# Block transposes that write in runs, and a layer that carries the permuted order of d and n

## The chip, the cores and the metric

The kernel runs on one core of one Trainium2 chip. The metric is the device time of one execution in microseconds (us); several runs are taken and their median is compared.

## The reference, cut to what matters

Two layers follow each other on x of shape (32, 64, 256); every batch row b has its own condition vector of 64 numbers.

```python
# layer 0: a gated feed-forward block with quantised second weight
scale = cond @ norm_w.T + 1.0
h = x * (scale[:, None, :] * rsqrt(mean(x * x) + EPS))
val, gate = split(h @ up_w.T)                       # 2 x 1024 columns
h = val * gelu(gate)
x = act_quant(h) @ weight_quant(down_w).T + x
# layer 1: an adapter whose weights a hypernetwork makes, one pair for each b
Wd_b = Wd + 0.1 * (cond @ Wdd.T + bdd).reshape(B, 128, 256)    # (b, n, d)
Wu_b = Wu + 0.1 * (cond @ Wdu.T + bdu).reshape(B, 256, 128)    # (b, d, n)
down = relu(einsum('bld,bnd->bln', x, Wd_b) + bd)
out = x + einsum('bln,bdn->bld', down, Wu_b) + bu
```

Wdd and Wdu have 32768 rows of 64 numbers each (8 MB each); they are most of what is read from memory. The order in which the 256 d and the 128 n are summed is free, as long as both factors of a product have the same one. Everything is float32, except for the quantised operands.

## The kernel before, in words

The 2048 rows of x are cut into 16 tiles t of 128 rows (two batch rows each). A first stage loads and splits the weights. Then comes a loop of 16 tiles, in which layer 0 of tile t and one sixteenth of the hypernetwork run side by side. A last stage does layer 1 for all tiles. Each engine has its own hand-written order of work, and semaphores join them.

In tile t TensorE does, in this order: `up(t,0)` (12 matmuls of 512 columns), `generate_d(t)` (L814: 8 products, which the trace counts as 16 matmuls), the transposes of x1(t-2) (L833) and of the normalised x(t+1) (L765), `up(t,1)`, `generate_u(t)` (L825, 16 matmuls), and `down(t-1)` (L801). `generate_d` and `generate_u` write the same PSUM bank `gen_ps`: `generate_u(t)` waits until VectorE has moved the result of `generate_d(t)` out (`weights_d`, L576, into `WdT`), and `generate_d(t+1)` waits for `weights_u(t)` (L584, into `WuT`).

VectorE does in tile t: `hidden(t,0)` (L594, which needs ScalarE's gelu, L399), `weights_d(t)`, `hT_scale(t+1)` (L540), `hT_low(t+1)` (L550, which needs ScalarE's L393), `transpose_d(t+1)` (L561, two instructions), `hidden(t,1)`, the row maximum and its step (L672, L675, L678), `weights_u(t)`, `quantised(t)` (L651, which needs ScalarE's L411), `residual(t-1)` (L599 and L605, into `x1`), and `transpose_u(t+1)` (L571, two instructions). The block transposes (32 by 32) are there because the raw weights arrive with (d, n) rows along partitions and the 64 condition numbers along the free axis, while TensorE needs the condition numbers along partitions. A DMA brings rows r = 0..7 (Wdd) or 0..3 (Wdu) of one partition side by side; the block transpose turns a block's 32 partitions l into 32 columns. The destination is written in the order in which d = 8 l + r (or n = 4 l + r) counts up:

```python
src = nat_d[:, u, :].rearrange("p (q r k h) -> p k q r h", k=HH, h=32, q=ND // G)
dst = tr_d[:, k, :, :].rearrange("p q (l r) -> p q r l", l=32)
```

So consecutive elements that VectorE writes lie 8 elements (32 bytes) apart in `tr_d` and 4 elements (16 bytes) in `tr_u`. GpSimd normalises x (L319) and adds `bu` to x1 (`add_bu`, L326). SyncE issues all loads but one, the quantised tiles' DMA transposes (L288) and the stores, in one order; `load_d(t+2)` and `load_u(t+2)` are issued in tile t. Before the loop VectorE also adds `bdd` and `bdu` to `Wd` and `Wu` (L640, L641), and TensorE transposes the sums (L751, L753).

In the last stage, for each tile: `l1_down` (L885), ScalarE's `copy_dn` (L478), a transpose (L895), ScalarE's `relu` with the bias `bd` (L484), `l1_up` (L904), VectorE's `finish` (L699), and a store.

Of the kernel before, what the change touches and what calls it, by code (L numbers as in the profile page):

```python
# [5 lines left out]
def build_program(nc, x, cond, norm_w, up_w, down_w, Wd, bd, Wu, bu, Wdd, bdd, Wdu, bdu, out):  # L6
# [8 lines left out]
    ALU, ACT, AX = mybir.AluOpType, mybir.ActivationFunctionType, mybir.AxisListType  # L15

    P = 128
    B, L, D = x.shape
    H = cond.shape[1]
    F = down_w.shape[1]  # L20
    N = Wd.shape[0]
    T = B * L // P
    BT = P // L
    KD = D // P
# [4 lines left out]
    HH = H // 32  # L29
    ND = N // T  # L30
    NU = D // T
    EPS, DELTA_SCALE, QMAX = 1e-6, 0.1, 127.0
    ROUND = 1.5 * 2.0 ** 23
    assert (P, B, L, D, H, F, N) == (128, 32, 64, 256, 64, 1024, 128)
# [4 lines left out]
    wdd_v = Wdd.rearrange("(c q p r) h -> c p q (r h)", q=ND // G, p=P, r=D // 32)  # L39

    wdu_v = Wdu.rearrange("(c q p r) h -> c p q (r h)", q=NU // G, p=P, r=N // 32)

    ctx = ExitStack()
    with ctx:
# [10 lines left out]
        ident = sb("ident", [P, P])  # L55
        ident16 = sb("ident16", [P, P], bf16)
        ones = sb("ones", [P, P])
        x_sb = sb("x_sb", [P, T * D])
        x1b = x_sb
# [10 lines left out]
        tr_d = sb("tr_d", [P, HH, ND // G, D])  # L70
        tr_u = sb("tr_u", [P, HH, NU // G, N])
# [7 lines left out]
        bd_sb = sb("bd_sb", [P, 1])  # L79
        bu_sb = sb("bu_sb", [P, D])  # L80
# [21 lines left out]
        ystep = [sb(f"ystep{u}", [P, 1]) for u in range(2)]  # L102
        x1 = [sb(f"x1_{u}", [P, D]) for u in range(2)]
        dnc = [sb(f"dnc{u}", [P, N]) for u in range(2)]
# [5 lines left out]
        wd_nat = hidr[:, 0:D]  # L110
        bdd_nat = hidr[:, D:2 * D]
        wu_nat = hidr[:, 2 * D:3 * D].rearrange("p (k n) -> p k n", n=N)
        bdu_nat = hidr[:, 3 * D:4 * D].rearrange("p (k n) -> p k n", n=N)
# [7 lines left out]
        y_ps = pb("y_ps", [P, 512])  # L121
# [4 lines left out]
        base_ps = y_ps  # L126
# [4 lines left out]
        dn_ps = [val_ps[0], gate_ps[0]]  # L131
# [6 lines left out]
        s_bias_in = sem("s_bias_in")  # L138
# [29 lines left out]
        s_base = sem("s_base")  # L168
# [72 lines left out]
        @block.sync  # L241
        def _(sp):
            def load_d(c, u):
                if not early(c, 2):
                    sp.wait_ge(s_tr_d, c - 1)
                sp.dma_start(nat_d[:, u, :].rearrange("p (q m) -> p q m", q=ND // G),
                             wdd_v[c]).then_inc(s_wdd_in[u], 16)

            def load_u(c, u):
                if not early(c, 2):  # L250
                    sp.wait_ge(s_tr_u, c - 1)
                sp.dma_start(nat_u[:, u, :].rearrange("p (q m) -> p q m", q=NU // G),
                             wdu_v[c]).then_inc(s_wdu_in[u], 16)

            x_v = x_sb[:, :].rearrange("p (t d) -> p t d", d=D)

            up_v = up_w.rearrange("(g c j p) d -> c p g j d", p=P, c=CH, j=UPG)
            up_nat_v = up_nat.rearrange("p (g c j) d -> p c g j d", c=CH, j=UPG)

            def load_x(g):  # L260
                sp.dma_start(x_v[:, XG[g]:XG[g + 1], :], x_rows[:, XG[g]:XG[g + 1], :]).then_inc(s_x_in[g], 16)

            load_x(0)
            sp.dma_start(norm_sb[:, :, :], norm_w.rearrange("(k p) h -> p k h", p=P)).then_inc(s_norm_in, 16)
            for g in range(2):
                sp.dma_start(up_nat_v[:, 0, g], up_v[0][:, g]).then_inc(s_up_in[0], 16)
            load_d(0, 0)
            load_u(0, 0)
            for g in range(2):
                sp.dma_start(up_nat_v[:, 1, g], up_v[1][:, g]).then_inc(s_up_in[1], 16)  # L270
            sp.dma_start(wd_nat[:, :], Wd).then_inc(s_base_in, 16)
            sp.dma_start(bdd_nat[:, :], bdd.rearrange("(n d) -> n d", d=D)).then_inc(s_base_in, 16)
            sp.dma_start(wu_nat[:, :, :], Wu.rearrange("(k p) n -> p k n", p=P)).then_inc(s_base_in, 16)
            sp.dma_start(bdu_nat[:, :, :], bdu.rearrange("(k p n) -> p k n", p=P, n=N)).then_inc(s_base_in, 16)
            load_x(1)
            load_d(1, 1)
            sp.dma_start(down_nat[:, :, :], down_w.rearrange("(k p) f -> p k f", p=P)).then_inc(s_down_in, 16)
            load_u(1, 1)
            load_x(2)
            sp.dma_start(bd_sb[:, :], bd[:, None]).then_inc(s_bias_in, 16)  # L280
            sp.dma_start(bu_sb[:, :], bu[None, :].to_broadcast((P, D))).then_inc(s_bias_in, 16)

            def transpose_q(t, u):


                sp.wait_ge(s_down_in, 16)
                sp.wait_ge(s_q, t + 1)
                sp.dma_start_transpose(qT[u][:, :, :], q16[u][:, :]).then_inc(s_qT[u], 16)  # L288

            def tile(t, u):  # L290
                if not early(t, 1):
                    transpose_q(t - 1, 1 - u)
                if has_chunk(t + 2):
                    load_d(t + 2, u)
                    load_u(t + 2, u)

            over_tiles(sp, tile)
            transpose_q(T - 1, 1)
            for t in range(T):
                sp.wait_ge(s_fin, t + 1)  # L300
                sp.dma_start(out_rows[:, t, :], x1b[:, t * D:t * D + D]).then_inc(s_out, 16)
            sp.wait_ge(s_out, 16 * T)

        @block.gpsimd
        def _(pool):
# [15 lines left out]

            def add_bu(t, u):

                pool.wait_ge(s_bias_in, 16 * 2)
                pool.wait_ge(s_x1, t + 1)
                nc.gpsimd.tensor_tensor(x1b[:, bass.ds(t * D, D)], x1[u][:, :], bu_sb[:, :],  # L326
                                        ALU.add).then_inc(s_x1b, 1)

            def tile(t, u):
# [37 lines left out]
        def _(act):  # L367
# [106 lines left out]
            def copy_dn(t, u):  # L474
                act.wait_ge(s_dn_ps, t + 1)
                if not early(t, 2):
                    act.wait_ge(s_dnT_ps, t - 1)
                nc.scalar.activation(dnc[u][:, :], dn_ps[u][:, 0:N], ACT.Copy).then_inc(s_dnc, 1)  # L478

            def relu(t, u):  # L480
                act.wait_ge(s_dnT_ps, t + 1)
# [1 line left out]
                    act.wait_ge(s_up_ps, t - 1)  # L483
                nc.scalar.activation(dn[u][:, :], dnT_ps[:, 0:P], ACT.Relu, bias=bd_sb[:, :]).then_inc(s_dn, 1)  # L484

            act.wait_ge(s_bias_in, 16 * 2)
            head = LAG + 3
            for t in range(head):
                copy_dn(t, t % 2)
# [15 lines left out]
        def _(dve):  # L505
# [47 lines left out]
            def transpose_d(c, u, loads):  # L553

                dve.wait_ge(s_wdd_in[u], 16 * loads)
                if not early(c, 1):
                    dve.wait_ge(s_gd_ps, c)
                for k in range(HH):
                    src = nat_d[:, u, :].rearrange("p (q r k h) -> p k q r h", k=HH, h=32, q=ND // G)
                    dst = tr_d[:, k, :, :].rearrange("p q (l r) -> p q r l", l=32)  # L560
                    last = nc.vector.transpose(dst, src[:, k])  # L561
                last.then_inc(s_tr_d, 1)

            def transpose_u(c, u, loads):
                dve.wait_ge(s_wdu_in[u], 16 * loads)
                if not early(c, 1):
                    dve.wait_ge(s_gu_ps, c)
                for k in range(HH):
                    src = nat_u[:, u, :].rearrange("p (q r k h) -> p k q r h", k=HH, h=32, q=NU // G)
                    dst = tr_u[:, k, :, :].rearrange("p q (l r) -> p q r l", l=32)  # L570
                    last = nc.vector.transpose(dst, src[:, k])  # L571
                last.then_inc(s_tr_u, 1)

# [23 lines left out]
            def residual(t, u):  # L597

                nc.vector.tensor_tensor(ystep[u][:, :], step[u][:, :], wmean[:, :], ALU.mult).then_inc(s_ystep, 1)  # L599
                dve.wait_ge(s_ystep, t + 1)  # L600
                dve.wait_ge(s_y, t + 1)
                if not early(t, 2):
                    dve.wait_ge(s_x1T_ps, t - 1)
                    dve.wait_ge(s_x1b, t - 1)
                nc.vector.scalar_tensor_tensor(x1[u][:, :], y_ps[:, 0:D], ystep[u][:, :],  # L605
                                               x_sb[:, bass.ds(t * D, D)], ALU.mult, ALU.add).then_inc(s_x1, 1)

            def low_part(k):

# [27 lines left out]
            transpose_u(0, 0, 1)  # L637

            dve.wait_ge(s_base_in, 16 * 4)
            nc.vector.scalar_tensor_tensor(wd_nat, bdd_nat, DELTA_SCALE, wd_nat, ALU.mult, ALU.add)  # L640
            nc.vector.scalar_tensor_tensor(wu_nat, bdu_nat, DELTA_SCALE, wu_nat, ALU.mult, ALU.add).then_inc(s_base, 1)  # L641
            for k in range(UPN // 2, UPN):
                low_part(k)

# [68 lines left out]
        def _(pe):  # L713
# [32 lines left out]
            def transpose_base():  # L746

                pe.wait_ge(s_base, 1)
                pe.wait_ge(s_scale, 1)
                for k in range(KD):  # L750
                    nc.tensor.transpose(base_ps[:, k * N:k * N + N], wd_nat[:, k * P:k * P + P], ident[:, :])  # L751
                for k in range(KD):
                    last = nc.tensor.transpose(base_ps[:, KD * N + k * P:KD * N + k * P + P], wu_nat[:, k, :],  # L753
                                               ident[:, :])
                last.then_inc(s_baseT_ps, 1)

            def transpose_x(t, u):
# [189 lines left out]
```

## Time and profile before

| | |
|---|---|
| median of 3 runs | 227.62 us (226.98 to 227.7) |
| span of the profiled execution, first to last instruction | 226.0 us |
| TensorE busy | 210.6 us, 93% of the span |
| VectorE busy | 184.7 us, 82% |
| ScalarE / GpSimd busy | 77.2 us / 29.9 us |
| granted TensorE clock | 1.000 over the whole span |

The span leaves out what lies before the first and after the last instruction; the median stands 1.62 us above it. Busy times are unions of modelled intervals, so a busy TensorE still can have room. The stages of the span: preparation until about 13 us, then tiles 0 to 15 until about 202 us, of which tiles 3 to 14 repeat one pattern, then layer 1 until 226 us.

### The profile page before, as it was taken

How to read it: one execution, taken by the hardware profiler on the slowest of the kernel's cores; microseconds unless marked ns; L12 is line 12 of the kernel's file. 1: busy time of each engine (PE TensorE's matmuls, PEld its weight loads, DVE VectorE, ACT ScalarE, POOL GpSimd, SP SyncE). 2: the span in 40 equal slices, each digit the busy share in tenths (PEclk: the TensorE clock that was granted, in tenths of full speed). 3: DMA queues.
4: the chain of work that ended last, by engine and by line, in shares of the span. 5: the costliest groups of instructions: out<-in, count | busy, mean ns of one | idle time of the engine just before them, and what ended most of it. 6: DMA issues, size and time to landing. Idle time of an engine off the chain costs nothing.

```text
span 226.0 us, 4300 instructions
## 1 busy us (share of the span) xinstructions
PE 210.6 (93%) x1421; PEld 172.7 (76%) x1421; DVE 184.7 (82%) x304; ACT 77.2 (34%) x168; POOL 29.9 (13%) x65
## 2 busy tenths in 40 slices
PE   6998998998989898989898989898989899999995
PEld 5887887887878787878787878787878787865662
DVE  2499899998999899989998999889898989874233
ACT  4137596813131312222222222222221222244352
POOL 2200540072010111101020202020201010110100
PEclk9999999999999999999999999999999999999999
DMA  5999944252616170708080807070706120207233
GB/s 164 346 353 377 346 107 166 45 187 40 195 28 204 21 211 9 223 1 231 0 232 0 232 0 222 11 213 19 207 25 171 61 46 3 46 1 125 83 100 118
DMA packets 38014, 29.20 MB, mean 129 GB/s; under 512 B 18420, under 2 KB 33652, under 8 KB 38004
## 3 DMA queue, kind: packets, MB, share of 16 engines
q1 hardware_dynamic: 37872, 29.04, 44.4%
q8 instruction: 6, 0.10, 0.2%
q14 instruction: 4, 0.03, 0.1%
q10 hardware_dynamic: 132, 0.03, 0.1%
HBM read 22.77 MB, written 2.10 MB: 110 GB/s over the span
## 4 chain that ended last, share of the span: by engine, by line
DVE 50%; PE 31%; issue 8%; DMA 5%; ACT 5%; DVEq 1%; SPq 1%
DVE tr_d L561 15%; PE gen_ps L814 12%; DVE amax L672 9%; DVE WuT L584 7%; DVE hid L594 6%; PE val_ps L781 4%; PE gate_ps L781 4%; DVE WdT L576 4%; ACT hT_hi L393 3%; DMA x1T<-in_L_cond_up_w 3%; DMA qT<-q 2%; DVE tr_u L571 2%; DVE upT_lo L612 2%; PE val_ps L904 2%; PE gate_ps L904 2%
## 5 line engine op out<-in xcount | busy, mean ns | idle before, releaser
L814 PEld LDWEIGHTS gen_ps<-cdiag,tr_d 128*128 128x128 f32 x256 | 29.8, 192 | 14.1 <-issue 14.1
L814 PE MATMUL gen_ps<-cdiag,tr_d 128*128 128x128 f32 x256 | 32.3, 279 | 8.1 <-DVE WuT L584 7.9
L411 ACT ACTIVATE hidr<-hid,istep 128x1024 f32<-128x1024 f32 x16 | 18.4, 1150 | 56.8 <-DVE istep L678 56.8
L825 PEld LDWEIGHTS gen_ps<-cdiag,tr_u 128*128 128x128 f32 x256 | 29.9, 192 | 5.5 <-issue 5.3
L561 DVE STREAM_TRANSPOSE tr_d<-nat_d 128x512 f32<-128x512 f32 x32 | 33.1, 1113 | 0.0
L825 PE MATMUL gen_ps<-cdiag,tr_u 128*128 128x128 f32 x256 | 32.2, 279 | 0.7 <-DVE WdT L576 0.3
L571 DVE STREAM_TRANSPOSE tr_u<-nat_u 128x512 f32<-128x512 f32 x32 | 32.8, 1102 | 0.0
L326 POOL TENSOR_TENSOR x_sb<-x,bu_sb 128x256 f32 (+1 forms) x16 | 11.8, 735 | 141.7 <-DVE x L605 141.7
L781 PE MATMUL gate_ps<-upT_hi,hT_hi 128*128 128x512 f32 x64 | 27.9, 436 | 0.0
L781 PE MATMUL val_ps<-upT_hi,hT_hi 128*128 128x512 f32 x64 | 25.5, 399 | 0.0
L781 PE MATMUL gate_ps<-upT_hi,hT_lo 128*128 128x512 f32 x64 | 25.5, 398 | 0.0
L781 PE MATMUL val_ps<-upT_hi,hT_lo 128*128 128x512 f32 x64 | 25.4, 397 | 0.0
L781 PE MATMUL gate_ps<-upT_lo,hT_hi 128*128 128x512 f32 x64 | 25.3, 395 | 0.0
L781 PE MATMUL val_ps<-upT_lo,hT_hi 128*128 128x512 f32 x64 | 25.2, 393 | 0.0
L594 DVE TENSOR_TENSOR hid<-val_ps,gel 128x512 f32<-128x512 f32 x32 | 21.9, 683 | 0.9 <-ACT gel L399 0.9
L672 DVE TENSOR_REDUCE amax<-hid 128x1 f32<-128x1024 f32 x16 | 19.5, 1219 | 0.5
L399 ACT ACTIVATE gel<-gate_ps 128x512 f32<-128x512 f32 x32 | 18.6, 582 | 2.4 <-PE val_ps L781 2.4
L393 ACT ACTIVATE hT_hi<-hT 128x256 fp32r<-128x256 f32 x16 | 6.7, 417 | 37.1 <-DVE hT L540 22.0
L801 PE MATMUL y_ps<-wqT,qT 128*128 128x256 bf16 x128 | 16.6, 273 | 0.7 <-ACT wqT L450 0.5
L584 DVE TENSOR_TENSOR WuT<-gen_ps,base_u 128x512 f32 (+1 forms) x16 | 16.9, 1055 | 0.0
L576 DVE TENSOR_TENSOR WdT<-gen_ps,base_d 128x512 f32 (+1 forms) x16 | 16.8, 1052 | 0.0
L651 DVE TENSOR_SCALAR q<-hidr 128x1024 bf16<-128x1024 f32 x16 | 11.4, 714 | 4.5 <-ACT hidr L411 4.5
(112 smaller groups left out, 280.1 us busy)
## 6 DMA issues: line engine op xcount, KB each, us to landing
nat_d<-in_L_cond_Wdd SPq DMA_DIRECT2D x16, 512.0 KB, 3.4
nat_u<-in_L_cond_Wdu SPq DMA_DIRECT2D x16, 512.0 KB, 4.2
x1T<-in_L_cond_up_w SPq DMA_DIRECT2D x4, 512.0 KB, 7.7
out<-x_sb SPq DMA_DIRECT2D x16, 128.0 KB, 1.7
x_sb<-in_x SPq DMA_DIRECT2D x1, 1536.0 KB, 14.0
down_nat<-in_L_cond_down_w SPq DMA_DIRECT2D x1, 1024.0 KB, 9.1
x_sb<-in_x SPq DMA_DIRECT2D x2, 256.0 KB, 4.7
qT<-q SPq DMA_TRANSPOSE x16, 3.1
```

The lines of the kernel that those rows point to most:

```text
L399: nc.scalar.activation(gel[:, c, :], gate_ps[c][:, :], ACT.Gelu).then_inc(s_gel, 1)
L411: nc.scalar.activation(hidr[:, :], hid[:, :], ACT.Copy, scale=istep[:, :], bias=ROUND).then_inc(s_hidr, 1)
L561: last = nc.vector.transpose(dst, src[:, k])
L571: last = nc.vector.transpose(dst, src[:, k])
L576: nc.vector.tensor_tensor(WdT[:, :, :, bass.ds(c * ND, ND)].rearrange("p k b n -> p k n b"), gen_ps[:, :].rearrange("p (k n b) -> p k n b" ...
L584: nc.vector.tensor_tensor(WuT[:, :, bass.ds(c * NU, NU)].rearrange("p b d -> p d b"), gen_ps[:, :].rearrange("p (d b) -> p d b", b=B), bas ...
L594: nc.vector.tensor_tensor(hid[:, c * FC:c * FC + FC], val_ps[c][:, :], gel[:, c, :], ALU.mult).then_inc(s_hid, 1)
L672: nc.vector.tensor_reduce(amax[:, :], hid[:, :], AX.X, ALU.max, apply_absolute_value=True).then_inc(s_amax, 1)
L781: last = nc.tensor.matmul(ps[:, :], a[u][:, k, :], w[:, k, col:col + FC], start=n == 0, stop=n == len(terms) - 1)
L801: last = nc.tensor.matmul(y_ps[:, 0:D], qT[u][:, k, :], wqT[:, k, :], start=k == 0, stop=k == KF - 1)
L814: last = nc.tensor.matmul(gen_ps[:, at:at + P], tr_d[:, k, q, kd * P:kd * P + P], cdiag[:, k, :, :].rearrange("p g b -> p (g b)"), start=k ...
L825: last = nc.tensor.matmul(gen_ps[:, q * P:q * P + P], tr_u[:, k, q, :], cdiag[:, k, :, :].rearrange("p g b -> p (g b)"), start=k == 0, sto ...
```

## The change

The block transposes write `tr_d` and `tr_u` in runs of 32 consecutive elements (128 bytes): position 32 r + l then holds d = 8 l + r (or n = 4 l + r). Everything that meets this order is adapted:

- `residual` writes x1 in the permuted order of d: VectorE reads in natural order and writes with steps of 128 bytes. The matmuls and transposes of x1 are as before.
- `add_bu` on GpSimd reads x1 with steps of 128 bytes and writes the natural order back.
- `copy_dn` on ScalarE writes its result in the permuted order of n.
- `bd`, one number per partition, is loaded with 4 DMAs of 32 partitions in place of one of 128.
- The sums of `Wd` and `Wu` with their biases are written in permuted order into the buffers `x1[0]` and `x1[1]`, which are free then; the second sum becomes two instructions of 128 columns.

```diff
-            sp.dma_start(bd_sb[:, :], bd[:, None]).then_inc(s_bias_in, 16)
+            for r in range(RN):
+                sp.dma_start(bd_sb[32 * r:32 * r + 32, :], bd.rearrange("(l r) -> r l", r=RN)[r][:, None],
+                             allow_slow_non_contiguous=True).then_inc(s_bias_in, 16)
...
-                nc.gpsimd.tensor_tensor(x1b[:, bass.ds(t * D, D)], x1[u][:, :], bu_sb[:, :],
+                nc.gpsimd.tensor_tensor(as_d(x1b[:, bass.ds(t * D, D)]), order_d(x1[u][:, :]), as_d(bu_sb[:, :]),
...
-                nc.scalar.activation(dnc[u][:, :], dn_ps[u][:, 0:N], ACT.Copy).then_inc(s_dnc, 1)
+                nc.scalar.activation(order_n(dnc[u][:, :]), as_n(dn_ps[u][:, 0:N]), ACT.Copy).then_inc(s_dnc, 1)
...
-                    dst = tr_d[:, k, :, :].rearrange("p q (l r) -> p q r l", l=32)
+                    dst = tr_d[:, k, :, :].rearrange("p q (r l) -> p q r l", l=32)
...
-                    dst = tr_u[:, k, :, :].rearrange("p q (l r) -> p q r l", l=32)
+                    dst = tr_u[:, k, :, :].rearrange("p q (r l) -> p q r l", l=32)
...
-                nc.vector.scalar_tensor_tensor(x1[u][:, :], y_ps[:, 0:D], ystep[u][:, :],
-                                               x_sb[:, bass.ds(t * D, D)], ALU.mult, ALU.add).then_inc(s_x1, 1)
+                nc.vector.scalar_tensor_tensor(order_d(x1[u][:, :]), as_d(y_ps[:, 0:D]), ystep[u][:, :],
+                                               as_d(x_sb[:, bass.ds(t * D, D)]), ALU.mult, ALU.add).then_inc(s_x1, 1)
...
-            nc.vector.scalar_tensor_tensor(wd_nat, bdd_nat, DELTA_SCALE, wd_nat, ALU.mult, ALU.add)
-            nc.vector.scalar_tensor_tensor(wu_nat, bdu_nat, DELTA_SCALE, wu_nat, ALU.mult, ALU.add).then_inc(s_base, 1)
+            nc.vector.scalar_tensor_tensor(order_d(x1[0][:, :]), as_d(bdd_nat), DELTA_SCALE, as_d(wd_nat),
+                                           ALU.mult, ALU.add)
+            for k in range(KD):
+                last = nc.vector.scalar_tensor_tensor(order_n(x1[1][:, k * N:k * N + N]), as_n(bdu_nat[:, k, :]),
+                                                      DELTA_SCALE, as_n(wu_nat[:, k, :]), ALU.mult, ALU.add)
+            last.then_inc(s_base, 1)
```

The helpers are access patterns only and issue nothing:

```python
def order_d(rows):
    return rows.rearrange("p (r l) -> p l r", l=32)

def as_d(rows):
    return rows.rearrange("p (l r) -> p l r", l=32)
```

`order_n` and `as_n` are the same for n.

## Rows read from the trace of the kernel before

**Rows 1.** The page: busy time by engine, and the granted clock in 40 slices.

```profile
PE 210.6 (93%) x1421; PEld 172.7 (76%) x1421; DVE 184.7 (82%) x304; ACT 77.2 (34%) x168; POOL 29.9 (13%) x65
...
PEclk9999999999999999999999999999999999999999
```

**Rows 2.** Waits between 53.23 and 191.96 us: waiter, releaser, total, times, longest.

```profile
PE gen_ps L814 <- DVE WuT L584: 7.4, 12, 0.6
```

**Rows 3.** VectorE's timeline over one tile: start, duration, then the idle time before.

```profile
114.50 0.67 DVE L594 TENSOR_TENSOR hid<-val_ps,gel 128x512 f32<-128x512 f32 x1
...
116.88 0.42 DVE L550 TENSOR_TENSOR hT_lo<-hT,hT_hi 128x256 fp32r<-128x256 f32 x1 [0.48 <-ACT hT_hi L393]
117.22 2.05 DVE L561 STREAM_TRANSPOSE tr_d<-nat_d 128x512 f32<-128x512 f32 x2
119.10 0.70 DVE L594 TENSOR_TENSOR hid<-val_ps,gel 128x512 f32<-128x512 f32 x1
...
121.41 1.06 DVE L584 TENSOR_TENSOR WuT<-gen_ps,base_u 128x512 f32 x1
122.81 0.69 DVE L651 TENSOR_SCALAR q<-hidr 128x1024 bf16<-128x1024 f32 x1 [0.34 <-ACT hidr L411]
...
123.89 0.48 DVE L605 SCALAR_TENSOR_TENSOR x<-y_ps,ystep,x_sb 128x256 f32<-128x256 f32 x1 [0.32 <-DVE ystep L599]
124.29 2.06 DVE L571 STREAM_TRANSPOSE tr_u<-nat_u 128x512 f32<-128x512 f32 x2
```

**Rows 4.** The chain that ended last: generate_d of tile 3 and tile 15, 12 tiles apart.

```profile
53.23 2.02 PE gen_ps L814 x16
...
191.96 2.02 PE gen_ps L814 x16
```

**Rows 5.** Timeline of TensorE over the same tile.

```profile
111.16 2.02 PE L814 MATMUL gen_ps<-cdiag,tr_d 128*128 128x128 f32 x16 [0.61 <-DVE WuT L584]
...
116.04 0.40 PE L781 MATMUL val_ps<-upT_hi,hT_lo 128*128 128x512 f32 x1
116.29 2.02 PE L825 MATMUL gen_ps<-cdiag,tr_u 128*128 128x128 f32 x16
...
121.60 0.40 PE L781 MATMUL val_ps<-upT_hi,hT_lo 128*128 128x512 f32 x1
122.62 2.02 PE L814 MATMUL gen_ps<-cdiag,tr_d 128*128 128x128 f32 x16 [0.62 <-DVE WuT L584]
```

**Rows 6.** Groups of instructions: count, busy time, mean ns of one, idle before.

```profile
L561 DVE STREAM_TRANSPOSE tr_d<-nat_d 128x512 f32<-128x512 f32 x32 | 33.1, 1113 | 0.0
L571 DVE STREAM_TRANSPOSE tr_u<-nat_u 128x512 f32<-128x512 f32 x32 | 32.8, 1102 | 0.0
...
L594 DVE TENSOR_TENSOR hid<-val_ps,gel 128x512 f32<-128x512 f32 x32 | 21.9, 683 | 0.9 <-ACT gel L399 0.9
...
L576 DVE TENSOR_TENSOR WdT<-gen_ps,base_d 128x512 f32 (+1 forms) x16 | 16.8, 1052 | 0.0
...
L326 POOL TENSOR_TENSOR x_sb<-x,bu_sb 128x256 f32 (+1 forms) x16 | 11.8, 735 | 141.7 <-DVE x L605 141.7
...
L618 DVE STREAM_TRANSPOSE cond4T<-cond 128x64 f32<-128x64 f32 x1 | 0.2, 245 | 3.8 <-DMA cond<-in_cond 3.8
```

**Rows 7.** Timeline, 14 to 45 us: SyncE's queue, TensorE, VectorE, ScalarE.

```profile
14.86 6.41 SPq L280 DMA_DIRECT2D bd_sb<-in_L_cond_bd  x1
...
18.65 0.44 PE L751 MATMUL y_ps<-ident,hidr 128*128 128x128 f32 x2 [0.69 <-DVE hidr L641]
...
36.45 2.03 DVE L561 STREAM_TRANSPOSE tr_d<-nat_d 128x512 f32<-128x512 f32 x2
...
44.28 0.60 ACT L399 ACTIVATE gel<-gate_ps 128x512 f32<-128x512 f32 x1
```

**Rows 8.** Timeline of the last stage around one ScalarE copy.

```profile
215.98 0.28 ACT L478 ACTIVATE dnc<-gate_ps 128x128 f32<-128x128 f32 x1 [0.58 <-PE gate_ps L885]
...
217.15 0.33 PE L895 MATMUL gen_ps<-ident,dnc 128*128 128x128 f32 x1
```

**Rows 9.** The page: DMA issues, KB each, median us from issue to landing.

```profile
nat_d<-in_L_cond_Wdd SPq DMA_DIRECT2D x16, 512.0 KB, 3.4
```

More of the change, by code:

```diff
@@ L31, in build_program @@
     NU = D // T
+    RD = D // 32
+    RN = N // 32
     EPS, DELTA_SCALE, QMAX = 1e-6, 0.1, 127.0
@@ L41, in build_program, with order_n, as_n @@
     wdu_v = Wdu.rearrange("(c q p r) h -> c p q (r h)", q=NU // G, p=P, r=N // 32)
+    def order_d(rows):
+        return rows.rearrange("p (r l) -> p l r", l=32)
+    def as_d(rows):
+        return rows.rearrange("p (l r) -> p l r", l=32)
+    def order_n(rows):
+        return rows.rearrange("p (r l) -> p l r", l=32)
+    def as_n(rows):
+        return rows.rearrange("p (l r) -> p l r", l=32)
     ctx = ExitStack()
@@ L322, in add_bu @@
             def add_bu(t, u):
-                pool.wait_ge(s_bias_in, 16 * 2)
+                pool.wait_ge(s_bias_in, 16 * (RN + 1))
                 pool.wait_ge(s_x1, t + 1)
-                nc.gpsimd.tensor_tensor(x1b[:, bass.ds(t * D, D)], x1[u][:, :], bu_sb[:, :],
+                nc.gpsimd.tensor_tensor(as_d(x1b[:, bass.ds(t * D, D)]), order_d(x1[u][:, :]), as_d(bu_sb[:, :]),
                                         ALU.add).then_inc(s_x1b, 1)
@@ L484, in relu @@
                 nc.scalar.activation(dn[u][:, :], dnT_ps[:, 0:P], ACT.Relu, bias=bd_sb[:, :]).then_inc(s_dn, 1)
-            act.wait_ge(s_bias_in, 16 * 2)
+            act.wait_ge(s_bias_in, 16 * (RN + 1))
             head = LAG + 3
@@ L750, in transpose_base @@
                 for k in range(KD):
-                    nc.tensor.transpose(base_ps[:, k * N:k * N + N], wd_nat[:, k * P:k * P + P], ident[:, :])
+                    nc.tensor.transpose(base_ps[:, k * N:k * N + N], x1[0][:, k * P:k * P + P], ident[:, :])
                 for k in range(KD):
-                    last = nc.tensor.transpose(base_ps[:, KD * N + k * P:KD * N + k * P + P], wu_nat[:, k, :],
-                                               ident[:, :])
+                    last = nc.tensor.transpose(base_ps[:, KD * N + k * P:KD * N + k * P + P],
+                                               x1[1][:, k * N:k * N + N], ident[:, :])
                 last.then_inc(s_baseT_ps, 1)
```

## The prediction, on record before the changed kernel was seen

> **What bounds the kernel now.** I began with the page's busy shares [rows 1]. TensorE is at 93% and VectorE at 82%, at full clock throughout. By these alone TensorE is the bound, and cheaper VectorE work would be worth little. The waits say otherwise. In tiles 3 to 14 `generate_d` waits 12 times for VectorE's `weights_u`, 7.4 us in all [rows 2]. So once in each tile TensorE stands still for VectorE. The third view, VectorE's timeline over one tile, shows the reason: from the `hid` at 114.50 us to the end of `tr_u` at 126.35 us it has no gap but three short ones of 0.48, 0.34 and 0.32 us, in which it waits for ScalarE or for its own last result [rows 3]. The next tile's first `hid` can only follow `tr_u`. VectorE's order is full, and the tile lasts as long as that order.
>
> The length of a tile is taken between `generate_d` of tile 3 at 53.23 us and of tile 15 at 191.96 us: 138.73 / 12 = 11.56 us [rows 4]. Tiles of 11.46 and 2 x 11.56 - 11.46 = 11.66 us alternate. In the short kind, which starts at 111.16, `generate_d` starts at 122.62. The last matmul before it started at 121.60, and at the other seam of the tile (116.04, then 116.29) the next group follows after 0.25 us. So TensorE was ready at 121.85 and lost 0.77 us [rows 5]. The longer kind has that loss as well. Without it a tile would be 11.46 - 0.77 = 10.69 us. I take that as TensorE's own length for both kinds, since they issue the same matmuls; the other 0.2 us of the long kind are then also a wait, for `WdT`. At most 11.56 - 10.69 = 0.87 us per tile is to be had, however much VectorE saves.
>
> **What the transposes will cost.** There are 64 of them: 32 at 1113 ns (write steps of 32 bytes) and 32 at 1102 ns (16 bytes) [rows 6]. No row shows a 512-element transpose that writes in runs, so two rows bound it. First, `hid` and `WdT` are both two-input operations on 512 elements out of PSUM; `hid` writes in runs and takes 683 ns, `WdT` writes with large steps and takes 1052 ns [rows 6]. The steps thus cost 369 ns, or 0.72 ns per element. A transpose without them: 1107 - 369 = 738 ns. Second, the one small transpose, 64 elements written in runs, takes 245 ns [rows 6]. If the 512-element ones already cost the same per element, the slope would be (1107 - 245) / 448 = 1.92 ns, and 245 - 64 x 1.92 = 122 ns would be left as the fixed part, which is little for an instruction on this engine. That speaks for a steeper price in the stepped ones only. I take 738 ns, a gain g of 0.37 us each. The bounds are g = 0, where the price lies in the transpose itself, and g = 0.42 (the transposes at `hid`'s 683 ns).
>
> The Trainium skill, "Vector Engine (DVE) Microarchitecture Reference", section 3.8, says that the 32 by 32 array is pipelined to sustain one element per cycle per lane. With the 0.96 GHz of "VectorE: DVE Perf Modes" (Specifications) an estimate is 245 + 448 / 0.96 = 712 ns, g = 0.39. The small row cannot tell this from g = 0.37, and the sum would not move; what the rule speaks against is g = 0.
>
> **What the change adds.**
> - `residual` writes 256 elements with steps of 128 bytes, on VectorE, once per tile: 256 x 0.72 = 0.18 us. It reads as before. Bounds 0 and 0.37 (twice the rate).
> - The base sums, once, on the preparation's path: 512 stepped elements, 0.37 us, and one instruction more, whose own part I put at 0.12 us (from the fit above): 0.5 us. Bounds 0.1 and 0.8.
> - `add_bu` on GpSimd, 735 ns now, reads with steps [rows 6]. GpSimd waited 141.7 us before these 16 instructions, so up to a doubling, 0.74 us each, is hidden by that idle time. If the cover were gone, `residual` two tiles later would wait for `x1` to be free. The sum takes 0. Here the Trainium skill ("GPSIMD Engine Reference", section 7) gives 2.9 in place of 1.9 cycles per element for reads with steps over 8 bytes, which would be about 1.1 us; no run here shows it yet.
> - `copy_dn` on ScalarE in the last stage: 0.28 us, ends at 216.26, and the transpose that needs it starts at 217.15 [rows 8]. There are 0.89 us of cover for 128 elements; even at a doubled 0.28 us it costs nothing. Without cover it would be 0.1 us in each of 16 steps.
> - Four loads of `bd` for one. SyncE was held 6.41 us by the one [rows 7]; behind it stand `bu`, `load_d(2)` and `load_u(2)`, and then the DMA transpose of tile 0. I read the 6.41 us as a full queue, since large loads were outstanding, and so add three ordinary issues of some 0.4 us, 1.3 us in all. `load_d(2)` is needed at 36.45 by `tr_d` [rows 7], so that is hidden. If the cover is gone, see the fourth case.
> - The matmuls, weight loads and transposes on TensorE read contiguous data as before: 0.
>
> **The sum.** VectorE's tile would be 11.56 - 4 x 0.37 + 0.18 = 10.26 us, under TensorE's 10.69. So TensorE sets the pace and VectorE waits 0.4 us in each tile, most likely before the second `hid`, for gelu. Is a loop between the two still too long? Counted from `generate_d`, the last matmul of `up(t,1)` ends at 116.44 - 111.16 = 5.28. Gelu takes 0.6, so `hid` can start at 5.95. `WuT` starts 121.41 - 119.10 = 2.31 later, lasts 1.06 [rows 3], and with the 0.15 from its end at 122.47 to the next `generate_d` at 122.62 frees `gen_ps` at 9.5, 1.2 us before it is needed at 10.69. So the wait for `weights_u` disappears. Gain in 12 tiles: 12 x 0.87 = 10.4 us.
>
> Before tile 3 the path mixes engines. The four first transposes save 4 x 0.37 = 1.5 and the base sums give back 0.5. But TensorE waited only 0.69 us for those sums [rows 7], since it then has to finish the transposes of `up_w`, so it starts 0.7 us earlier. `tr_u(1)` and the path into tile 1, with 2 transposes and VectorE full, bring it to about 1.3. In tile 2 gelu comes at 44.28 only, behind ScalarE's sums of squares [rows 7], so nothing is added until `tr_d(3)`, which gives another 0.74. That makes 2.0 us at `generate_d(3)`; bounds 1.0 and 3.0.
>
> After tile 15's `generate_d` the path is TensorE, the last quantisation with its DMA, and TensorE's steps of layer 1. I count 0; `residual(15)` ends before TensorE has got to the transpose of its result. Bounds: a loss of 0 to 0.4.
>
> Sum: 226.0 - 10.4 - 2.0 = 213.6 us of span. The median stood 1.6 us above the span, so **215.2 us**, 5.5% faster.
>
> **The other ways it can go.**
> 1. *Transposes cheaper by less, VectorE still the bound.* TensorE becomes the bound only if 11.56 + 0.18 - 4g is at most 10.69, that is g of 0.26 or more, a transpose of 0.84 us or less. With g = 0.18 the tile is 11.02: gain 12 x 0.54 = 6.5 and about 1.3 before, 219.8 us. For it speaks that `WdT` and `hid` differ also in an operand that is broadcast; against it that g has 0.1 us to spare.
> 2. *The price is in the transpose itself, g = 0* (slower). Then only the added costs are left: 15 x 0.18 in `residual`, which is on VectorE's full order, and 0.5 for the base sums, 3.2 us: 230.8 us. The point from which it decides is 4g = 0.18, a transpose less than 0.05 us cheaper. For it speaks that steps of 16 and of 32 bytes cost the same [rows 6]; against it `WdT` beside `hid`, and the fixed part above.
> 3. *A new wait takes the place of the old.* If the second `hid` of a tile came later than 5.95 after `generate_d` by over 1.2 us, because of ScalarE, the loop through `weights_u` would again hold TensorE. With 0.4 us of it left in each tile the gain is 5 us less: 220 us.
> 4. *Each of the four `bd` loads holds SyncE 6.4 us.* Then `load_d(2)` is issued 19.2 us later, at about 41, and lands at 44.4 with the 3.4 us that such loads take [rows 9], where `tr_d(2)` wants it at about 35.2. That is 9.2 us of stall, once: 224.4 us. Against it: the loads issued right after took 0.4 us.
>
> **Chances and range.** The forecast 0.74, the first case 0.10, the second 0.07, the third 0.05, the fourth 0.04. Within the forecast the time lies between 213.8 (3.0 us gained before tile 3, and 0.4 of the 1.6 us offset less) and 217 (1.0 gained, 0.4 lost at the end, and 0.05 us per tile left over). The range takes in the first and third case: 213.5 to 220. A change within 0.3% is about what a measurement of this kernel cannot tell from none. Only g between some 0.04 and 0.08 would give that, 0.02. Faster: 0.91; slower: 0.07, the second case.
>
> **What the profile after would show.** Right: transposes near 740 ns, `residual` near 670 ns, tiles of 10.7 us between `generate_d` of tiles 3 and 15, no wait of `generate_d` for `WuT` to speak of, VectorE idle before the second `hid` with gelu as releaser, and its busy time down by 64 x 0.37 - 3 - 0.4 = some 20 us. TensorE should be at 97% or so. Wrong: transposes still at 1.1 us; or transposes at 740 ns, but a TensorE that goes on waiting in each tile, and then the releaser tells for whom. A granted clock below 1 would undo my 10.69, which comes from rows at full clock.

## The result

The changed kernel takes 212.69 us in the median of 4 runs (212.41 to 213.11), against 227.66 us for the kernel before beside it. The ratio is 0.934, 95% interval 0.932 to 0.937: 6.6% faster. The forecast was 215.2 us, 5.5% faster, with 213.5 to 220 as its range. The direction and the change of bound came true. The time lies 0.8 us under the lower end of the range.

The page of the changed kernel (its span is 210.6 us), to be read beside [rows 1]:

```profile
PE 203.0 (96%) x1421; PEld 172.6 (82%) x1421; DVE 165.7 (79%) x305; ACT 80.3 (38%) x168; POOL 32.2 (15%) x65
...
PEclk9999999999999999999999999999999999999999
```

Its groups of instructions, which answer to [rows 6]; the line numbers have moved by about 20:

```profile
L346 POOL TENSOR_TENSOR x_sb<-x,bu_sb 128x256 f32 (+1 forms) x16 | 13.7, 859 | 122.2 <-DVE x L625 122.2
...
L581 DVE STREAM_TRANSPOSE tr_d<-nat_d 128x512 f32<-128x512 f32 x32 | 20.8, 686 | 0.0
L591 DVE STREAM_TRANSPOSE tr_u<-nat_u 128x512 f32<-128x512 f32 x32 | 20.5, 679 | 0.0
...
L625 DVE SCALAR_TENSOR_TENSOR x<-y_ps,ystep,x_sb 128x256 f32<-128x256 f32 x16 | 10.7, 669 | 3.7 <-DVE ystep L619 2.7
...
L498 ACT ACTIVATE dnc<-gate_ps 128x128 f32<-128x128 f32 x8 | 3.1, 394 | 5.3 <-PE gate_ps L909 5.3
```

The block transposes fell from 1107 to 683 ns, 0.42 us each, which was the upper bound. `residual` went from 484 to 669 ns (0.18 forecast, 0.185 measured). `add_bu` went from 735 to 859 ns and `copy_dn` from 277 to 394 ns.

The wait of VectorE for gelu in the changed kernel between 50.64 and 176.63 us, the same 12 tiles as in [rows 2]:

```profile
DVE hid L614 <- ACT gel L419: 1.0, 4, 0.3
```

No wait of `generate_d` for `WuT` is left in these tiles. It is now VectorE that waits before a `hid` for gelu, as forecast, but only 4 times and 1.0 us in all, where 0.4 us in each tile was forecast. TensorE's order and VectorE's lie closer together than the prediction had them.

TensorE's timeline over the seams before `generate_d` and `generate_u` of one tile, to be read beside [rows 5]:

```profile
102.99 0.39 PE L805 MATMUL val_ps<-upT_hi,hT_lo 128*128 128x512 f32 x1
103.22 1.95 PE L838 MATMUL gen_ps<-cdiag,tr_d 128*128 128x128 f32 x16
105.00 0.38 PE L857 MATMUL y_ps<-ident,x 128*128 128x128 f32 x2
...
108.01 0.40 PE L805 MATMUL val_ps<-upT_hi,hT_lo 128*128 128x512 f32 x1
108.25 1.95 PE L849 MATMUL gen_ps<-cdiag,tr_u 128*128 128x128 f32 x16
110.03 1.04 PE L825 MATMUL y_ps<-wqT,qT 128*128 128x256 bf16 x8
```

And `generate_d` of tiles 3 and 15, in the same view:

```profile
50.64 1.95 PE L838 MATMUL gen_ps<-cdiag,tr_d 128*128 128x128 f32 x16
...
176.63 1.95 PE L838 MATMUL gen_ps<-cdiag,tr_d 128*128 128x128 f32 x16
```

These two rows with [rows 4] cut the gain of the profiled execution, 226.0 - 210.6 = 15.4 us, into three:

| stretch | before | after | gain | forecast |
|---|---|---|---|---|
| up to `generate_d(3)` | 53.23 | 50.64 | 2.6 | 2.0 |
| 12 tiles | 138.73 (11.56 each) | 125.99 (10.50 each) | 12.7 | 10.4 |
| from `generate_d(15)` on | 34.0 | 34.0 | 0 | 0 |

So 2.3 of the 3 us that were not foreseen lie in the 12 tiles. A tile takes 10.50 us, where I had 10.69 as TensorE's own length. It can't be shorter than TensorE's length, so that number was too high. Look at the seam of `generate_u`, where the kernel before shows hardly a wait. From the last `up` matmul to the group it is 0.25 us in [rows 5] and 0.24 us here. From the group to what follows it was 1.86 us, as this further row of the kernel before shows beside the 116.29 of [rows 5], and is 110.03 - 108.25 = 1.78 us now:

```profile
118.15 0.38 PE L801 MATMUL y_ps<-wqT,qT 128*128 128x256 bf16 x2
```

From the start of this group to the next work it is 0.08 us shorter. The rows of the weight loads (PEld) say what differs. First `generate_u` and `generate_d` of the kernel before, then `generate_d` and `generate_u` of the changed one:

```profile
116.26 1.86 PEld L825 LDWEIGHTS gen_ps<-cdiag,tr_u 128*128 128x128 f32 x16 [0.26 <-issue]
...
121.37 0.19 PEld L781 LDWEIGHTS val_ps<-upT_hi,hT_lo 128*128 128x128 f32 x1
122.59 1.86 PEld L814 LDWEIGHTS gen_ps<-cdiag,tr_d 128*128 128x128 f32 x16 [1.02 <-issue]
```

```profile
102.76 0.19 PEld L805 LDWEIGHTS val_ps<-upT_hi,hT_lo 128*128 128x128 f32 x1
103.00 1.98 PEld L838 LDWEIGHTS gen_ps<-cdiag,tr_d 128*128 128x128 f32 x16
...
108.02 1.99 PEld L849 LDWEIGHTS gen_ps<-cdiag,tr_u 128*128 128x128 f32 x16
```

Before, the first weights of `generate_u` are loaded at 116.26, 0.03 us ahead of its first matmul at 116.29, and those of `generate_d` at 122.59, 0.03 us ahead of 122.62. After, they are loaded at 103.00 and 108.02, while the last `up` matmul runs, 0.22 and 0.23 us ahead of 103.22 and 108.25. That gave theory 1: a group that is held by a semaphore loses, beside the wait, the early load of its first weights. Its rival, theory 2: VectorE's stepped writes slow TensorE's reads, so that 1.86 and 10.69 were true for stepped writes.

### The profile page after: what moved, and what is told of

The parts are those of the page before. It is cut to its first block, busy times and chain, and to the rows that moved or that the text cites. A ratio compares the mean times of both kernels' runs of the same rounds, so it can differ in the third digit from the quotient of the medians.

```text
span 210.6 us, 4304 instructions
## 1 busy us (share of the span) xinstructions
PE 203.0 (96%) x1421; PEld 172.6 (82%) x1421; DVE 165.7 (79%) x305; ACT 80.3 (38%) x168; POOL 32.2 (15%) x65
## 4 chain that ended last, share of the span: by engine, by line
PE 77%; DVE 8%; DMA 5%; SPq 4%; ACT 3%; issue 2%; DVEq 0%
PE val_ps L805 19%; PE gate_ps L805 19%; PE gen_ps L838 12%; PE gen_ps L849 11%; PE y_ps L825 6%; DMA hidr<-in_L_cond_bdu 3%; DMA qT<-q 2%; PE y_ps L857 2%; PE val_ps L928 2%; PE gate_ps L928 2%; PE gen_ps L919 1%; PE t_ps L789 1%; PE val_ps L909 1%; DVE amax L696 1%; PE gate_ps L909 1%
## 5 line engine op out<-in xcount | busy, mean ns | idle before, releaser
L838 PEld LDWEIGHTS gen_ps<-cdiag,tr_d 128*128 128x128 f32 x256 | 30.7, 192 | 2.1 <-issue 1.1
L346 POOL TENSOR_TENSOR x_sb<-x,bu_sb 128x256 f32 (+1 forms) x16 | 13.7, 859 | 122.2 <-DVE x L625 122.2
L849 PEld LDWEIGHTS gen_ps<-cdiag,tr_u 128*128 128x128 f32 x256 | 31.0, 192 | 1.3
L838 PE MATMUL gen_ps<-cdiag,tr_d 128*128 128x128 f32 x256 | 31.3, 275 | 0.1
L849 PE MATMUL gen_ps<-cdiag,tr_u 128*128 128x128 f32 x256 | 31.2, 275 | 0.0
L419 ACT ACTIVATE gel<-gate_ps 128x512 f32<-128x512 f32 x32 | 19.1, 597 | 28.3 <-PE val_ps L805 28.3
L614 DVE TENSOR_TENSOR hid<-val_ps,gel 128x512 f32<-128x512 f32 x32 | 21.3, 665 | 5.2 <-ACT gel L419 5.2
L581 DVE STREAM_TRANSPOSE tr_d<-nat_d 128x512 f32<-128x512 f32 x32 | 20.8, 686 | 0.0
L591 DVE STREAM_TRANSPOSE tr_u<-nat_u 128x512 f32<-128x512 f32 x32 | 20.5, 679 | 0.0
L805 PEld LDWEIGHTS val_ps<-upT_hi,hT_lo 128*128 128x128 f32 x64 | 12.1, 189 | 3.0
```

The lines of the kernel that those rows point to most:

```text
L419: nc.scalar.activation(gel[:, c, :], gate_ps[c][:, :], ACT.Gelu).then_inc(s_gel, 1)
L614: nc.vector.tensor_tensor(hid[:, c * FC:c * FC + FC], val_ps[c][:, :], gel[:, c, :], ALU.mult).then_inc(s_hid, 1)
L805: last = nc.tensor.matmul(ps[:, :], a[u][:, k, :], w[:, k, col:col + FC], start=n == 0, stop=n == len(terms) - 1)
L838: last = nc.tensor.matmul(gen_ps[:, at:at + P], tr_d[:, k, q, kd * P:kd * P + P], cdiag[:, k, :, :].rearrange("p g b -> p (g b)"), start=k ...
L849: last = nc.tensor.matmul(gen_ps[:, q * P:q * P + P], tr_u[:, k, q, :], cdiag[:, k, :, :].rearrange("p g b -> p (g b)"), start=k == 0, sto ...
```

## The experiments

The tile lengths below are always `generate_d(15)` minus `generate_d(3)`, divided by 12, from the profile of that kernel. Ratios are to the kernel before, beside it. `half_stepped`, `runs_only`, `costs_only`, `runs_d_only`, `step_two` and `natural_rows` leave out a part of what the right result needs, as their expectations say, and `half_max` and `fewer_mm` compute a little less; they are there for the times alone.

**Stepped writes, but less of them.** From tile 1 on, half of the block transposes are left out.

```diff
-                for k in range(HH):
+                for k in range(HH if early(c, 1) else 1):
                     src = nat_d[:, u, :].rearrange(...)
```

(the same in `transpose_u`)

> The kernel before, with its stepped writes, but from tile 1 on only one of the two instructions of each block transpose (the second half of the condition numbers stays as tile 0 left it, so half of the hypernetwork product is stale). VectorE's order per tile falls to 11.56 - 2 x 0.94 = 9.7 us, below TensorE's. Theory 1 (a group that has to wait also loses the early load of its first weights; the layout of the writes does not touch TensorE): tile of 10.49 us as in the changed kernel, generate groups at 1.78 us, 212.0 to 213.5 us in all. Theory 2 (stepped writes by VectorE slow TensorE's reads, so that 10.69 was true for stepped writes): groups stay between 1.82 and 1.86, tile of 10.6 to 10.7 us, 214 to 215.5 us.

Measured: 213.49 us, ratio 0.937 (0.933 to 0.942), tile of 10.49 us. TensorE's timeline of it:

```profile
103.57 0.39 PE L781 MATMUL val_ps<-upT_hi,hT_lo 128*128 128x512 f32 x1
103.80 1.95 PE L814 MATMUL gen_ps<-cdiag,tr_d 128*128 128x128 f32 x16
105.58 0.38 PE L833 MATMUL y_ps<-ident,x 128*128 128x128 f32 x2
```

The group takes 105.58 - 103.80 = 1.78 us. A transpose that writes in steps runs beside it:

```profile
104.12 1.11 DVE L571 STREAM_TRANSPOSE tr_u<-nat_u 128x512 f32<-128x512 f32 x1
```

So theory 2 falls: the stepped writes do not lengthen the group.

**Writes in runs, and VectorE loaded again.**

```diff
+                nc.vector.tensor_reduce(spare[u][:, :], hid[:, :], AX.X, ALU.max, apply_absolute_value=True)
                 nc.vector.tensor_reduce(amax[:, :], hid[:, :], AX.X, ALU.max,
```

> The changed kernel with one more row maximum over 1024 columns in each tile, ahead of the real one (1.13 us of VectorE from start to start, result unused). VectorE's order per tile becomes 10.07 + 1.13 = 11.2 us or a little more, again over TensorE's. Both theories: VectorE is the bound again, tiles of 11.2 to 11.4 us, 221 to 224 us. Theory 1: generate groups take 1.86 us again and the wait for WuT is back, although all writes are in runs. Theory 2: the wait is back, but the groups stay at 1.78 us.

Measured: 227.88 us, ratio 1.001 (0.997 to 1.004), tile of 11.40 us. Both kinds of group stand side by side in its timeline:

```profile
104.19 1.95 PE L851 MATMUL gen_ps<-cdiag,tr_u 128*128 128x128 f32 x16
105.97 1.04 PE L827 MATMUL y_ps<-wqT,qT 128*128 128x256 bf16 x8
...
110.41 2.02 PE L840 MATMUL gen_ps<-cdiag,tr_d 128*128 128x128 f32 x16 [0.60 <-DVE WuT L605]
112.27 0.38 PE L859 MATMUL y_ps<-ident,x 128*128 128x128 f32 x2
```

and its weight loads:

```profile
103.96 1.98 PEld L851 LDWEIGHTS gen_ps<-cdiag,tr_u 128*128 128x128 f32 x16
110.38 1.86 PEld L840 LDWEIGHTS gen_ps<-cdiag,tr_d 128*128 128x128 f32 x16 [1.00 <-issue]
```

`generate_u` does not wait: its weights come 0.23 us ahead, and it takes 1.78 us. `generate_d` waits: 0.03 us ahead, and 1.86 us. The first matmul of each group, in a view narrowed to it, shows where the 0.08 us are lost:

```profile
104.19 0.27 PE L851 MATMUL gen_ps<-cdiag,tr_u 128*128 128x128 f32 x1
...
110.41 0.35 PE L840 MATMUL gen_ps<-cdiag,tr_d 128*128 128x128 f32 x1 [0.60 <-DVE WuT L605]
```

Within one kernel, with all writes in runs, the waiting group loses 0.08 us at its first matmul, the one whose weights came late. That is theory 1. The tile was in the forecast interval, the whole was not: 4 us more than its upper end. `generate_d(3)` came at 53.27, 2.6 us later than in the changed kernel, and from `generate_d(15)` on it took 226.4 - 190.03 = 36.4 us in place of 34.0. I had counted nothing for either end, though the extra maximum lies on the path there too. In the last 26 us the granted clock was 0.93 in this profile (0.66 between 200 and 205 us); how much of the 2.4 us that was, was not separated.

**The destinations alone, and the added costs alone.** First the kernel before with only the two `(l r)` of the transposes' destinations changed to `(r l)`:

> The kernel before with only the two destinations of the block transposes in runs; residual, add_bu, copy_dn, bd and the base sums as before (the orders of d and n no longer match, so the sums pair wrong terms). If the added costs are hidden as forecast, but for the base sums: within 0.7 us of the changed kernel, 212.0 to 213.0 us. If they are on the path: 16 x 0.18 + 0.5, some 3 us, 209 to 210 us.

Measured: 212.21 us, ratio 0.931 (0.927 to 0.935), tile of 10.49 us. The intervals of this and of the changed kernel overlap. Second, the changed kernel with the two destinations put back:

> The changed kernel with the stepped destinations of the block transposes of before: only the added costs are left (orders of d and n do not match). Where VectorE is the bound they should show, as in the second case of the prediction: 12 tiles of 11.56 + 0.18 = 11.74 us and about 0.5 to 1 us before them, 230 to 231 us. If they are hidden here too: 227.7 us.

Measured: 229.29 us, ratio 1.006 (1.003 to 1.009), tile of 11.67 us, under the 230 to 231 us that were expected. Both together: the added costs are hidden while TensorE is the bound, and show where VectorE is. They were forecast at 0.18 us per tile and measured at 0.10. The profiles explain the difference: the instruction behind `residual` starts before it ends. From the start of `residual` to the start of the transpose it is 124.29 - 123.89 = 0.40 us in [rows 3], and in the changed kernel

```profile
103.16 0.67 DVE L625 SCALAR_TENSOR_TENSOR x<-y_ps,ystep,x_sb 128x256 f32<-128x256 f32 x1
...
103.66 1.28 DVE L591 STREAM_TRANSPOSE tr_u<-nat_u 128x512 f32<-128x512 f32 x2
```

0.50 us, so 0.10 more, not 0.185. This kernel is the second case of the prediction, priced there at 230.8 us; it takes 229.3.

**Half of the saving.** The kernel before with only `tr_d` in runs.

> The kernel before with only tr_d written in runs; tr_u keeps its 16-byte steps (the order of d no longer matches between the factors). From start to start a pair of transposes falls from 1.88 to 1.22 us in this order, so VectorE's tile becomes 11.56 - 0.66 = 10.9 us. Theory (the longer of two orders sets the tile, TensorE's being 10.49): tile of 10.8 to 10.95 us, a wait of generate_d for WuT of some 0.2 to 0.3 us, 216.5 to 218.5 us. If half of the saving were enough to hand the bound to TensorE: 10.5 us and 213 us.

Measured: 217.79 us, ratio 0.956 (0.953 to 0.959), tile of 10.86 us. It saves half of what all transposes save, as the first case of the prediction does with g of half the size, and VectorE keeps the bound. The expected wait did not show in the rows of the matmuls, which look full in this tile. It showed in the weight loads:

```profile
PEld gen_ps L814 <- issue: 5.7, 15, 0.6
...
PEld gen_ps L825 <- issue: 4.9, 15, 0.5
```

A group that waits for less time than the matmul ahead of it is busy shows no idle time of TensorE. The lost early load shows in the rows of the weight loads alone.

**How large a step may be.** The kernel before with two rows r interleaved, so that neighbouring writes lie 8 bytes apart:

```diff
-                    src = nat_d[:, u, :].rearrange("p (q r k h) -> p k q r h", k=HH, h=32, q=ND // G)
-                    dst = tr_d[:, k, :, :].rearrange("p q (l r) -> p q r l", l=32)
+                    src = nat_d[:, u, :].rearrange("p (g b k h) -> p k g b h", k=HH, h=32, b=2)
+                    dst = tr_d[:, k, :, :].rearrange("p q m -> p (q m)").rearrange("p (g l b) -> p g b l", l=32, b=2)
```

(the same in `transpose_u`)

> The kernel before with both destinations of the block transposes in steps of 8 bytes (neighbouring rows r are interleaved in pairs; the orders of d and n do not match). If the price belongs to each new 16-byte piece of memory that a write opens, two writes in one such piece are already cheap: transposes at 680 to 690 ns, tile of 10.49 us, 212.0 to 213.5 us. If every step other than one element pays: 1100 ns, tile of 11.56, 227.7 us. Something between, some 900 ns, gives 11.56 - 4 x 0.2 = 10.8 us and 216 to 218 us.

Measured: 212.02 us, ratio 0.930 (0.927 to 0.933), tile of 10.49 us. Its groups:

```profile
L561 DVE STREAM_TRANSPOSE tr_d<-nat_d 128x512 f32<-128x512 f32 x32 | 20.8, 688 | 0.0
L571 DVE STREAM_TRANSPOSE tr_u<-nat_u 128x512 f32<-128x512 f32 x32 | 20.7, 686 | 0.0
```

Steps of 4 and of 8 bytes cost 683 and 687 ns, steps of 16 and of 32 bytes 1102 and 1113 ns [rows 6]. The price is not that of leaving the unit step. By the Trainium skill, "SBUF — State Buffer", Specifications (TRN2), a memory line has 16 bytes and wants at least two hits for full bandwidth. The four measured steps agree with it: at 4 and 8 bytes two or more elements fall in one line, at 16 and 32 bytes only one.

**Is TensorE now the only bound of a tile?** The changed kernel with the row maximum over half of the columns, `hid[:, FC:F]`:

> The changed kernel with the row maximum over 512 of the 1024 columns (0.53 us less VectorE in each tile; the quantisation step comes out smaller for some rows). If TensorE alone sets the tile: no change, tile of 10.49 us, 212 to 213.2 us. If VectorE still holds part of it: up to 0.2 us less per tile, 209.5 to 211 us.

Measured: 211.3 us, ratio 0.927 (0.924 to 0.930), tile of 10.49 us. In the tiles, 0.53 us less VectorE work gives next to nothing: 125.84 us for the 12 in place of 125.99, and the difference lies in tile 3, which took 10.63 us in the changed kernel. The median is 1.4 us lower, and the two profiles differ by 1.0 us: 0.3 before tile 3 (`generate_d(3)` at 50.33), the 0.15 in the tiles, and 0.5 behind `generate_d(15)` (209.6 - 176.17 = 33.4 us). I had forecast 212 to 213.2 us and overlooked that VectorE is still on the path outside the tiles.

**How long is VectorE's own order?** The changed kernel with one product fewer in each `up` group:

```diff
                     terms = [(a, w, k) for k in range(KD)
-                             for a, w in ((hT_hi, upT_hi), (hT_hi, upT_lo), (hT_lo, upT_hi))]
+                             for a, w in ((hT_hi, upT_hi), (hT_hi, upT_lo), (hT_lo, upT_hi))][:-1]
```

> The changed kernel with one of the six products left out in each of the four up groups of a tile (the low part of h times the high part of up_w for the second half of d), 4 x 0.234 = 0.93 us less TensorE in each tile: its order falls to 9.56. The tile should then be VectorE's, 10.27 us as extra_max gives it (11.40 - 1.13), with a wait for WuT back: 12 x 0.22 = 2.6 us less there and up to 1 us less in the tiles before and after, 208.5 to 210.5 us. If VectorE's order were really as short as 11.56 + 0.18 - 4 x 0.42 = 10.06: 206.5 to 208 us.

Measured: 209.52 us, with runs from 208.36 to 211.93, ratio 0.923 (0.916 to 0.930), tile of 10.26 us. The wait is back:

```profile
PE gen_ps L838 <- DVE WuT L604: 6.4, 15, 1.0
```

VectorE's order is 10.26 us long, the value of the prediction, though with other parts (below). TensorE's, with all matmuls, is 10.49. There are 0.23 us between the two bounds. This run also says how early the weights must come: those of `generate_u` are 0.08 to 0.15 us ahead here, and its groups take 1.78 to 1.81 us, so about half of the 0.22 us of lead is enough.

**Two waits at the end.** The changed kernel with `weights_u` of the last tile ahead of its row maximum, and the last `quantised` ahead of the first `finish`; beside it the changed kernel once more.

> The changed kernel with two moves at the end: in the last tile weights_u goes ahead of the row maximum (TensorE waited 0.40 us for it before the first transpose of layer 1), and the last quantised() goes ahead of the first finish() (TensorE waited 0.22 us for the DMA transpose of its result). What is moved back is waited for by nobody at once: ScalarE starts the last hidr 1.7 us after istep. If both waits lie on the path: 0.3 to 0.6 us less than after_again, and none of the tiles changed. If the DMA transpose then only waits for something else: no difference.

> The changed kernel once more, beside the two below on one chip: 212.3 to 213.1 us, tiles of 10.49 us, 210.3 to 211.5 us of span.

Measured: 212.34 us, ratio 0.934 (0.931 to 0.937), against 212.75 us, ratio 0.935 (0.931 to 0.938). In the profiles the end from `generate_d(15)` on is 0.5 us shorter (33.4 against 33.9 us), as forecast. In the times the two can't be told apart.

**Runs without a permuted order.** Built on the kernel before, with the loads arranged so that runs come out in natural order:

```diff
-    wdd_v = Wdd.rearrange("(c q p r) h -> c p q (r h)", q=ND // G, p=P, r=D // 32)
+    wdd_v = Wdd.rearrange("(c g q r l) h -> c g l (q r) h", q=ND // G, g=G, l=32, r=D // 32)
...
+                for g in range(G):
+                    sp.dma_start(nat_d[32 * g:32 * g + 32, u, :].rearrange("p (m h) -> p m h", h=H),
+                                 wdd_v[c][g]).then_inc(s_wdd_in[u], 16)
```

(the same for Wdu, and both destinations `(r l)`)

> Another way to write in runs, built on the kernel before: the DMA puts rows into partitions so that 32 neighbouring partitions hold 32 neighbouring d (or n), and the block transpose writes runs in natural order of d and n. Nothing behind it has to change (here the eight n and sixteen d of a chunk are not put in their right place, which costs no time). The price is in the loads: runs of 256 bytes in memory in place of 2 KB and 1 KB, and four DMAs of 32 partitions for each of one. If the loads stay hidden: 212 to 213 us as runs_only. If SyncE's issues (8 a tile of some 0.4 us, 3.2 us beside the 1.2 us of the DMA transpose) and the short runs only delay the first tiles: 213 to 217 us. If 1 MB in runs of 256 bytes takes over 10.5 us: DMA becomes the bound and the time exceeds 220 us.

Measured: 216.82 us, ratio 0.952 (0.948 to 0.956), tile of 10.49 us. The loads stay hidden in the tiles. At the start they don't; its queue of SyncE:

```profile
2.88 5.45 SPq L247 DMA_DIRECT2D nat_d<-in_L_cond_Wdd  x4
8.37 3.56 SPq L254 DMA_DIRECT2D nat_u<-in_L_cond_Wdu  x4
11.98 1.05 SPq L272 DMA_DIRECT2D x1T<-in_L_cond_up_w  x2
```

The second part of `up_w` is issued at 11.98 us, behind 9 us of short loads, and the first part comes late too:

```profile
10.68 1.11 PE L744 MATMUL val_ps<-ident,x1T 128*128 128x128 f32 x4 [3.17 <-DMA x1T<-in_L_cond_up_w]
```

Behind that wait of 3.17 us the granted clock was 0.50 between 11 and 14 us, which the loss at the start includes. `generate_d(3)` starts at 55.48 in place of 50.64. As the loads are ordered here, carrying the order through the layer is the better of the two ways. Not tried were `up_w` ahead of the short loads, and the right places of the n and d inside a chunk, which this kernel leaves out.

## Why the prediction was right in its mechanism, and which term put it outside its range

**The bound, and what releases it: right.** VectorE set the tile before and TensorE sets it now; half_max and fewer_mm show it from both sides. The loop through `weights_u` is as short as forecast: a second `hid` that waits for gelu starts 109.15 - 103.22 = 5.93 us after `generate_d` in the changed kernel, 5.95 in the prediction.

**The step that failed: TensorE's own length, "Without it a tile would be 11.46 - 0.77 = 10.69 us".** It is a mis-sized term and not a wrong mechanism. I corrected the tile for the wait that ended visibly, and took all other distances from a kernel in which both generate groups waited, or were released just in time. Both groups' weights came 0.03 us ahead there. At each of the two seams such a group lost 0.08 us more between its start and that of the next group, and about 0.02 us before its own start. 2 x 0.10 = 0.20 us per tile, and 10.69 - 0.20 = 10.49, the length measured in five kernels (half_stepped, runs_only, step_two, half_max, natural_rows; 10.50 in the changed one, where tile 3 took 10.63 and the others 10.49). Over 12 tiles 2.3 us are gone that way, more than the 0.8 by which the range was missed. The range had no allowance for this number, which I treated as given.

**The transposes:** taken at 738 ns, measured at 683, the bound of `hid`. So the step cost 0.42 us on 512 elements, 0.83 ns each, and not the 0.72 ns taken from `WdT` beside `hid`; `residual`, with 0.185 us on 256 elements, did pay 0.72 ns. The estimate from the Trainium skill ("Vector Engine (DVE) Microarchitecture Reference", section 3.8) was 712 ns; the trace gives less. It changed nothing in the sum, since VectorE is not the bound.

**VectorE's tile of 10.26 us: right by luck.** The duration of a transpose fell by 0.42 us, but in VectorE's order only the distance between starts counts. A pair took 119.10 - 117.22 = 1.88 us [rows 3] and takes, in extra_max, where VectorE is the bound again,

```profile
127.39 1.30 DVE L582 STREAM_TRANSPOSE tr_d<-nat_d 128x512 f32<-128x512 f32 x2
128.62 0.66 DVE L615 TENSOR_TENSOR hid<-val_ps,gel 128x512 f32<-128x512 f32 x1
```

1.23 us: 0.33 per transpose. `residual` added 0.10 and not 0.18. 11.56 - 4 x 0.33 + 0.10 = 10.34. The saving was taken 0.16 too large and the added cost 0.08 too large; the other 0.08, down to the 10.26 of fewer_mm, is not accounted for. The busy time fits the smaller saving: it fell by 19.0 us, where 20 were forecast.

**The added costs:** hidden, as forecast (runs_only). `add_bu` costs 0.12 us more, a sixth and not a doubling; the estimate of 1.1 us from the Trainium skill ("GPSIMD Engine Reference", section 7) for reads with large steps did not come about, 0.86 us did. `copy_dn` costs 0.12 us more; no matmul waits for it, weight loads wait for it 1.0 us in all in place of 0.8, and the stretch from `generate_d(15)` on is as long as before.

**`bd`:** the four loads held SyncE 8.60 us in place of 6.41, 2.2 us more where 1.3 were forecast; the fourth case (25.6 us) is out:

```profile
14.81 8.60 SPq L299 DMA_DIRECT2D bd_sb<-in_L_cond_bd  x4
```

**Before tile 3:** 2.0 forecast, 2.6 in the first profile, 53.23 - 50.97 = 2.3 in that of after_again, whose start resembles that of the kernel before (last section). Both lie within the bounds of 1.0 and 3.0. In after_again TensorE's wait for the base sums is gone, as forecast, and the first `generate_d` starts 19.14 - 18.58 = 0.56 us earlier, where 0.7 was forecast. In the first profile TensorE is there sooner and still waits 0.70 us for them, since VectorE has to wait for their load:

```profile
16.46 0.61 DVE L660 SCALAR_TENSOR_TENSOR x<-hidr 128x256 f32<-128x256 f32 x1 [0.93 <-DMA hidr<-in_L_cond_bdu]
```

From their start to that of the next instruction the sums took 17.37 - 16.46 = 0.91 us in place of 18.52 - 17.85 = 0.67, so 0.24 us more, where 0.5 was forecast.

## What to carry to other kernels

The length of an engine's order, read from a trace in which it waits, is an upper bound: here a waiting group also lost the early load of its first weights. Look at the weight loads' idle time as well as the matmuls', and compare each seam with one that surely does not wait. In an order that is full, count from start to start and not in durations. And a large saving on one engine is cut off at the next bound, here 0.23 us behind the first, so the second bound is the number to get exactly.

## What the runs showed that I had not expected

- Write steps of 8 bytes are as cheap as runs on VectorE (687 against 683 ns), steps of 16 bytes cost 1102 ns. For VectorE's time, interleaving by two would have been enough.
- The start of the first `up` matmul is not fixed. It lies at 12.09 us in one profile of the changed kernel and at 13.51 us in the other (after_again). The first transposes of `up_w` differ, first the one profile, then the other:

```profile
8.88 0.66 PE L766 MATMUL val_ps<-ident,x1T 128*128 128x128 f32 x4 [1.17 <-DMA x1T<-in_L_cond_up_w]
```

```profile
8.79 1.12 PE L766 MATMUL val_ps<-ident,x1T 128*128 128x128 f32 x4 [1.48 <-DMA x1T<-in_L_cond_up_w]
```

  The granted clock was 1.00 over this start in the one and 0.50 between 9 and 12 us in the other, the lower of its two levels, after TensorE had waited 1.48 us for the load. In the kernel before, the same four transposes take 1.12 us and the first `up` matmul starts at 13.16, yet the granted clock is shown as full. There 16 matmuls ahead of it, whose result nobody reads, also take 1.89 us in place of 1.07. First the kernel before, then the changed one:

```profile
6.84 1.89 PE L718 MATMUL gate_ps<-ident 128*128 128x128 bf16 x16
```

```profile
6.64 1.07 PE L742 MATMUL gate_ps<-ident 128*128 128x128 bf16 x16
```

  Why these two differ stays open. Of the 1.4 us between the two starts of the changed kernel, 0.3 us are left at `generate_d(3)`.
